# Factors of the query and key heads on VectorE in a fused kernel of two layers

**Trace summary.** How to read it: one execution, slowest core, us unless ns; L and a number is a source line. 1 busy time by engine, 2 the same in 40 slices (tenths; PEclk the granted TensorE clock), 3 DMA queues, 4 the chain that set the end, 5 groups by cost and what they waited for, 6 DMA issues and landing times.

```text
span 779.9 us, 10797 instructions
## 1 busy us (share of the span) xinstructions
PE 581.7 (75%) x3542; PEld 432.0 (55%) x3542; DVE 463.6 (59%) x1399; ACT 244.1 (31%) x487; POOL 340.7 (44%) x396
## 2 busy tenths in 40 slices
PE   3647889999998998998998988962770347572394
PEld 1435668678677677677677677541440135451262
DVE  3756747659679679679579575151351326452086
ACT  1213304535444444344354323310430113331000
POOL 2707013024027337337328348038016427777475
PEclk9769989999999999999999996885685569877597
DMA  9999900000000100100101101027000055762792
GB/s 350 348 267 359 333 0 1 1 1 1 2 0 30 59 1 36 51 0 36 50 0 41 37 0 56 4 98 285 0 7 11 4 177 151 219 218 99 282 417 89
DMA packets 45877, 80.35 MB, mean 103 GB/s; under 512 B 4326, under 2 KB 35890, under 8 KB 45328
## 3 DMA queue, kind: packets, MB, share of 16 engines
q1 hardware_dynamic: 35008, 57.40, 22.2%
q0 software_dynamic: 7680, 17.22, 6.2%
q10 hardware_dynamic: 3152, 5.26, 1.8%
HBM read 38.93 MB, written 45.68 MB: 108 GB/s over the span
## 4 chain that ended last, share of the span: by engine, by line
PE 39%; DVE 27%; issue 11%; DMA 9%; POOL 9%; ACT 4%; DVEq 1%; POOLq 0%; ACTq 0%
PE ps L711 7%; PE ps L767 5%; PE ps L778 5%; PE ps L700 4%; DMA mix_gx<-xdisp 3%; POOL xdisp L1467 3%; PE ps L628 3%; DMA routed<-mix_gy,mix_where 3%; DVE uc L1006 2%; DVE lnC_in L1239 2%; POOL routed L1484 2%; PE ps L673 2%; DVE KT L1133 2%; PE ps L789 2%; PE ps L736 2%
## 5 line engine op out<-in xcount | busy, mean ns | idle before, releaser
L1467 POOL DMA_INDIRECT xdisp<-send,slots x96 | 99.3, 1034 | 30.8 <-issue 30.8
L486 ACT ACTIVATE store_c<-ps 128x1024 f32<-128x1024 f32 x64 | 62.1, 1022 | 63.8 <-PE ps L767 63.7
L1484 POOL DMA_INDIRECT routed<-mix_gy,mix_where x64 | 62.3, 973 | 33.6 <-issue 17.1
L1409 POOL TENSOR_TENSOR rstdA<-mvA,ln_eps 128x2 f32<-128x2 f32 x8 | 1.5, 193 | 158.6 <-DVE mvA L989 158.6
L700 PE MATMUL ps<-x1hi,w13hi 128*128 128x256 f32 x256 | 62.2, 326 | 9.2 <-DVE hT L1081 9.2
L711 PE MATMUL ps<-w_sb,hT 128*128 128x256 f32 x256 | 62.5, 395 | 2.2 <-DVE hT L1081 2.2
L1434 POOL TENSOR_TENSOR rs<-rs,mhalf 128x20 f32<-128x20 f32 x16 | 58.6, 3675 | 0.6
L711 PEld LDWEIGHTS ps<-w_sb,hT 128*128 128x128 f32 x256 | 48.1, 195 | 15.7 <-issue 7.2
L628 PE MATMUL ps<-xT,win 128*128 128x256 f32 (+1 forms) x192 | 53.1, 425 | 2.8 <-ACT uc L422 1.7
L700 PE MATMUL ps<-x1lo,w13hi 128*128 128x256 f32 x256 | 53.9, 293 | 0.0
L700 PE MATMUL ps<-x1hi,w13lo 128*128 128x256 f32 x256 | 53.7, 293 | 0.0
(11 more groups left out here) (221 smaller groups left out, 1307.1 us busy)
## 6 DMA issues: line engine op xcount, KB each, us to landing
routed<-send SPq DMA_DIRECT2D x1, 12288.0 KB, 88.1
mix_wex<-routed SPq DMA_DIRECT2D x8, 1536.0 KB, 10.4
xdisp<-send SPq DMA_DIRECT2D x1, 8832.0 KB, 56.0
mix_gx<-xdisp SPq DMA_DIRECT2D x16, 552.0 KB, 4.3
mix_wex<-in_wexp SPq DMA_DIRECT2D x1, 6144.0 KB, 21.6
xtok<-in_x SPq DMA_DIRECT2D x1, 2048.0 KB, 18.0
w13raw<-in_w SPq DMA_DIRECT2D x2, 1024.0 KB, 21.0
out<-mix_lnE ACTq DMA_DIRECT2D x8, 256.0 KB, 2.2
```

The costliest lines, as they stand in the source:

```text
L486: nc.scalar.activation(prob[n % 2][:, 2 * p:2 * p + 2, :], ps[:, 3 + 2 * p:5 + 2 * p, :], ACT.Exp)\
L1467: Gp.indirect_dma_start(out=xdisp, out_offset=bass.IndirectOffsetOnAxis(ap=slots[:, t, k:k + 1], axis=0), in_=send[:, t, :], in_offset=Non ...
L1484: Gp.indirect_dma_start(out=routed, out_offset=bass.IndirectOffsetOnAxis(ap=where[:, j, i:i + 1], axis=0), in_=gy[:, j % YBUF, i, :], in_o ...
```

**Starting point.**

| what | before |
|---|---|
| time, median of 3 | 778.53 us |
| time of the profiled execution | 781.72 us |
| span of its profile | 779.9 us |
| TensorE busy | 581.7 us (75%) |
| VectorE busy | 463.6 us (59%) |
| GpSimd busy | 340.7 us (44%) |
| ScalarE busy | 244.1 us (31%) |
| mean granted TensorE clock | 0.863 |
| GpSimd's power for the head factors, 16 x 3675 ns | 58.6 us |

**Reference program.**

```python
EPS = 1.1920929e-07
def rmsnorm(x):
    return x * jax.lax.rsqrt(jnp.mean(x * x, axis=-1, keepdims=True) + EPS)
Q = (x @ Wq).reshape(B, T, HQ, Dh).transpose(0, 2, 1, 3)     # HQ 16, Dh 16
V = (x @ Wv).reshape(B, T, HKV, Dh).transpose(0, 2, 1, 3)    # HKV 4
Q = rmsnorm(Q)
K = rmsnorm(V)
Q = Q.reshape(B, HKV, g, T, Dh)
scores = jnp.einsum('bhgtd,bhsd->bhgts', Q, K)
```

**Change tried.** The sum of squares is followed, on VectorE, by the whole computation of the factors: minus half of the mean plus epsilon, a first guess by arithmetic on the bits of the float read as an integer, and three Newton steps of three instructions each. Each instruction waits for the one that it reads from. Both tiles are done at once, 40 factors in each partition. GpSimd's step is removed, and so are the waits for it.

```diff
+RSQRT_SEED = float(0x5F3759DF)
...
+        msh = sb("msh", [P, LT, HQ + HKV])
+        rs2 = sb("rs2", [P, LT, HQ + HKV])
...
-                ago(dve, "c_rs", b, 2, 2)
+                ago(dve, "c_q", b, 2, 2)
                 V.tensor_reduce(ms[:, :, :], sq[:, :, :].rearrange("p t (h d) -> p t h d", d=DH), AX_X, ALU.add)\
                     .then_inc(S["c_ms"], 1)
+                at(dve, "c_ms", b, 1, 1)
+                ch.link(V.tensor_scalar(msh[:, :, :], ms[:, :, :], RMS_EPS, -0.5, ALU.add, ALU.mult))
+                ch.link(V.tensor_scalar(rs2[:, :, :], ms[:, :, :], RMS_EPS, None, ALU.add))
+                ch.settle()
+                ch.link(V.tensor_scalar(rs[:, :, :].bitcast(I32), rs2[:, :, :].bitcast(I32), -0.5, RSQRT_SEED,
+                                        ALU.mult, ALU.add))
+                ch.settle()
+                for _ in range(3):
+                    ch.link(V.tensor_tensor(rs2[:, :, :], rs[:, :, :], rs[:, :, :], ALU.mult))
+                    ch.settle()
+                    ch.link(V.tensor_tensor(rs2[:, :, :], rs2[:, :, :], msh[:, :, :], ALU.mult))
+                    ch.settle()
+                    ch.link(V.scalar_tensor_tensor(out=rs[:, :, :], in0=rs2[:, :, :], scalar=1.5, in1=rs[:, :, :],
+                                                   op0=ALU.add, op1=ALU.mult))
+                    ch.settle()
...
                 for t in range(LT):
-                    at(dve, "c_rs", b, t + 1, 2)
...
-            def c_rs(b):
-                at(pool, "c_ms", b, 1, 1)
-                ago(pool, "c_q", b, 2, 2)
-                for t in range(LT):
-                    last = Gp.tensor_tensor(out=rs[:, t, :], in0=ms[:, t, :], in1=rms_eps[:, :], op=ALU.add)
-                last.then_inc(S["c_pool"], 1)
-                at(pool, "c_pool", b, 1, 2)
-                for t in range(LT):
-                    Gp.tensor_tensor(out=rs[:, t, :], in0=rs[:, t, :], in1=mhalf[:, :], op=ALU.pow)\
-                        .then_inc(S["c_rs"], 1)
...
-                at(pool, "c_pool", b, 2, 2)
+                at(pool, "c_pool", b, 1, 1)
...
-                     "B.ln1": lambda b: rstd_of("B", b), "B.ln2": b_rows, "C.qv": c_rs, "C.square": c_rows,
+                     "B.ln1": lambda b: rstd_of("B", b), "B.ln2": b_rows, "C.square": c_rows,
```

More of the change, by code:

```diff
@@ L247, in mixed_kernel @@
                    a_rstd a_kept a_Vi b_full b_free b_th b_g b_h b_ln b_x2T b_dve b_pool b_var b_rstd
-                   b_kept c_qv c_sq c_ms c_rs c_q c_v c_qt c_qtc c_ktc c_s c_p c_pv c_y c_den c_ssum c_yn c_wo c_ss
+                   b_kept c_qv c_sq c_ms c_q c_v c_qt c_qtc c_ktc c_s c_p c_pv c_y c_den c_ssum c_yn c_wo c_ss
                    c_rms c_wod c_tr c_x3 c_dve c_pool r_pool r_var r_rstd r_kept r_ln c_lg c_sc c_pick c_pos c_key
```

**Forecast.** VectorE and TensorE were taken to bind the loop's rounds together. Middle batches 13.0 + first 0.7 + seventh 2.1 - last 3.5 = 12.3 us of loss, so 791 us, range 784 to 806 us, slower 90%.

**After the run.** The kernel now needs 2.4% more time.

The changed kernel takes 798.87 us (median of 4, 797.5 to 802.13) against 780.16 us for the kernel before beside it (778.09 to 783.43). The ratio is 1.0242, with a 95% interval of 1.0188 to 1.0296: the kernel became slower, and whether by more than 2% the interval leaves open. The span of the profiled execution went from 779.9 to 795.9 us, 16.0 us more. The medians lie 18.7 us apart; the rest comes from which executions were profiled, one of 781.72 us before (1.6 us over its median) and one of 797.75 us after (1.1 us under its median).

What follows compares the result with a forecast made beforehand.

Steps and rivals of the forecast that it cites:

- Which engine sets the rounds: Loop rounds: VectorE, 3.83 of 4.00 us busy, and TensorE bind together; TensorE has no slack to swallow a delay.
- The strongest way to the other side: Loop: TensorE's queue absorbs most of the 2.6 us, 0.5 us a batch left, 777 us; faster given 4%.
- The price of the chain: VectorE: 12 small instructions of 128x40, 0.22 to 0.24 us each with hand-over, so 2.6 us a batch.
- Five middle batches pay 2.6 us each, 13.0 us: Middle batches of the loop: each pays the whole chain on VectorE, 2.6 us, 13.0 us together.
- The fall of the clock: TensorE's longer idle stretch each round lowers its granted clock: 2 to 4 us more a round, time nears 806 us.
- GpSimd's relief buys nothing in the loop: Loop: nothing GpSimd does after the powers is late, so taking away their 7.44 us a batch gains nothing there.
- First batch: First batch: 1.89 us of idle VectorE just behind the place, so it pays only 0.7 us.
- Seventh batch: Seventh batch: VectorE waits a little there anyway, so the loss is taken at 2.1 us.
- Last batch: Last batch: TensorE's turning no longer waits for late powers, starts all its work some 3.5 us earlier.

**Why the prediction was right in sign and range, and short by a third.**

The main cause of the outcome is that the powers ran on an engine with time to spare, while the 12 instructions that replace them stand in VectorE's queue, which was full (3.83 of 4 us busy there) and led TensorE. The 12 instructions alone, added to the kernel before with the powers kept, lengthened the five middle rounds (from the sum of squares of batch 1 to that of batch 6) by 18.7 us, of the 19.2 us that they lengthened by in the changed kernel.

- **Which engine sets the rounds: right.** The forecast was that VectorE has no gap between the sum of squares and the first use of the factors, and that TensorE behind it swallows nothing. In the round of batch 1, where neither clock nor sends interfere, VectorE's next work came 2.76 us later and the round was 2.73 us longer, so all of it went through. The strongest way to the other side, that waits further on make up for the delay, did not come about in any middle round.
- **The price of the chain: nearly right.** Forecast 2.6 us a batch, the low end of its own 0.22 to 0.24 us an instruction; measured 0.20 us each and 0.23 to 0.24 us from one to the next, 2.76 us in all.
- **"Five middle batches pay 2.6 us each, 13.0 us": the step that failed, by its size.** They paid 19.2 us. At its price in batch 1 the chain explains 5 x 2.76 = 13.8 us. Another 1.4 us is the same chain running slower in the four later rounds: VectorE's next work comes 2.94 to 3.18 us later there, as the conversion of the bits in it takes 0.46 us instead of 0.18 in three of them, and the next work starts 0.33 us behind the start of the last instruction instead of 0.24. The last 3.9 us go with the fall of TensorE's clock, and 3.9 us is also what came back when TensorE's gap was filled with three otherwise useless matmuls, which kept the granted clock at 1.00.
- **The fall of the clock was named only as a risk,** at 2 to 4 us a round and 806 us in all. It came, in four of the five rounds, but each fall cost only 0.6 to 1.7 us, which is what those rounds have over the delay on VectorE. The low clock lasted 6.8 us in two rounds and 3.4 us in the other two. Why no more of TensorE's slower work passed through was not isolated; VectorE, 3.48 of 4 us busy in the slow stretch of batch 5's round, waited only 0.38 us there for a tanh that TensorE had held up. In the likeliest case the fall should have stood as a term: the change takes TensorE's wait in one place from 0.94 to 4.1 us.
- **GpSimd's relief buys nothing in the loop: right.** With the Newton steps left out and the powers gone, the rounds cost 0.5 to 0.8 us for two instructions. In the changed kernel the sends run beside the chain, and the conversion of the bits took 0.46 us instead of 0.18 in three of the middle rounds. The Trainium skill, page "SBUF — State Buffer", section "Who interferes with whom", says that a tensor_scalar of VectorE in a two-port mode and GpSimd contend for a shared pair of ports, and that whoever issues first holds it for a whole instruction. Whether that lengthened the conversion no run here shows: with the powers kept, GpSimd's additions ran beside it in place of the sends, and it took 0.18 us, and so it did beside the sends with the Newton steps left out. The five rounds were then only 0.5 us shorter in all, so it is a small term.
- **First batch: forecast 0.7 us, measured 0.25 us.** VectorE had been waiting behind this place anyway: its next work started 3.50 us behind the start of the sum instead of 2.71 us, so 0.8 us later, and most of that was swallowed further on.
- **Seventh batch: forecast 2.1 us of loss, measured 3.5 us of gain.** The instructions did cost there: the keys came 0.8 us later behind the sum of squares. Then the round won 4.3 us back. TensorE's granted clock, at 0.50 to 0.74 from 464 to 496 us before the change, was low for only some 10 us of this round after it; this is the likely reason, read from one trace of each and not isolated. In the kernels tried, this one round took from 55.9 to 67.1 us, so no forecast of its term from one trace is worth much.
- **Last batch: forecast 3.5 us of gain, measured 2.9 us.** The forecast was that the turning of the heads waits for the late powers, and without them for the row copy and the routing scores. Before the change VectorE waited 3.27 and 1.32 us for the powers; after it the turning starts 0.41 us behind the routing scores. Sum of squares to keys went from 25.18 to 22.32 us, and to 21.58 us with the powers gone and the Newton steps left out. With the chain added and the powers kept it stayed at 25.08 us, with the same two waits, so it is the powers' absence that does it.
- **A term that was missing.** Between the keys of the last batch and the first transfer of the experts' rows, 2.7 us more passed (81.05 and 83.79 us). TensorE's clock was at 0.50 for 16 us from the keys on, where before the change it was at 0.50 for 8 us and then rose. This was seen in one trace each and not isolated.

In the profile the terms add up: 0.25 us for the first batch, 19.2 us for the middle ones, -3.5 and -2.9 us for the last two, 2.7 us ahead of the experts, 0.7 us in them and -0.5 us ahead of the first batch make 16.0 us, the difference of the spans. That the forecast of 12.3 us came as near as this is in part luck: the middle rounds were 6.2 us dearer than forecast and the seventh batch 5.6 us cheaper, and the two nearly cancel.

What stays open: what makes the chain up to 0.4 us slower in the later rounds, which also shows with one Newton step (VectorE's next work comes 1.77 us later instead of 1.34); when the clock falls and how much of its fall passes through; and the size of the loss in total time. The kernel before took 780.16 us in the median of 4 executions and 784.16 us in that of 19, so the loss is 18.7 us beside the one and would be 14.7 us beside the other.

**What to carry to other kernels.**

Busy time moved is not time won: 64 us less on GpSimd brought 3 us at one place, and 20 us more on VectorE cost 19 us, because one engine waited nowhere and the other had slack. Before moving small work, look at who ends the wait just behind it, and price a chain of small dependent instructions by the link, 0.23 us each here at 40 elements. Where a delay opens a gap of some microseconds in TensorE's work, put a fall of its clock into the sum; here a fall added 0.6 to 1.7 us to a round of 58 us.

**What the runs showed of the hardware.**

- The clock does not answer to one gap alone. In the rounds of batches 1 to 5, with waits of TensorE of 2.7 us at the same place in three rounds of one run, the clock fell behind two and held behind one; behind 2.4 to 2.5 us it held all three times, behind 3.9 to 4.1 us it fell each of eight times.
- The integer conversion of 128x40 on VectorE took 0.45 to 0.46 us all nine times that it began 0.52 to 0.54 us into one of GpSimd's indirect sends (of 0.97 to 0.98 us), and 0.18 us all seven times that it began 0.25 to 0.44 us into one. What stands behind that was not isolated.
- Added matmuls can shorten a kernel: three of 128x512 in a gap kept the granted clock at 1.00 and took 3.0 us off the span, and 3.9 us off five rounds.
- With the clock at 1.00, a delay on VectorE came out as the lengthening of the round, to within 0.1 us in most rounds (3.17 to 3.20 us of delay, 3.21 to 3.23 us of round).
- Rounds of two kernels whose GpSimd work differs by 8 us a round agreed up to batch 6 to 0.24 us at worst (61.46 and 61.22 us) and mostly to 0.1 us (62.38 and 62.42 us, 62.08 and 62.03 us).
- The kernel before took from 777.78 to 789.29 us in 19 runs, 1.5% from end to end, while its first five rounds in one trace took 57.70 to 57.75 us. In such rounds a few tenths of a microsecond can be told apart; in the total time they can't.
